# Other places for the products of the maxima, the sums and the tallies in an attention loop

### What is the reference?

```python
def _L0_xattn_ref(q, k, v, Wq, Wk, Wv, bv, Wo, bo):   # 16 heads of 32, B = 4, S = 1024
    ...
    scores = jnp.einsum('bhsd,bhtd->bhst', qh, kh) * scale
    mask = jnp.triu(jnp.ones((Sq, Sq), dtype=bool), k=0).at[0, 0].set(False)
    scores = jnp.where(mask, -jnp.inf, scores)
    probs = jax.nn.softmax(scores, axis=-1)
    out = jnp.einsum('bhst,bhtd->bhsd', probs, vh)
    ...
x = x + _L0_xattn_ref(_layernorm(x, axis=-1), ctx_1024, ctx_1024, ...)
x = x + _L0_ffn_ref(_layernorm(x, axis=-1), ...)
```

### Which lines change?

The orders `FIRST` and `LATE`, the division `SHARE` (per group 6, 8, 8, 7, 11, 8 chunks before, and 5, 7, 9, 9, 10, 8 after) and the places `TALLY_AFTER` get other values. `invert` is split into `turn_sums` (the transpose of the sums) and the rest, and the places of these two, of the reading of the tallies and of the multiplication become pairs of group and number of the maximum that they stand before: the transpose moves from the start of the second group to the fifth maximum of the first, the rest of the inversion to the sixth place of the second group, the tallies' reciprocal from the fourth to the sixth place of the first group, and the multiplication from the start of the third group to its sixth place. ScalarE's copy of the share moves from ahead of step 5 to behind its last exponential.

```diff
--- before.py
+++ after.py
@@ -949,12 +949,12 @@
     UNIT0 = [sum(UNITS[:k]) for k in range(NS + 1)]
     DIAG = [k for k, (sh, j) in enumerate(STEPS) if P * j >= CH * sh]
 
-    FIRST = [(1, 0), (3, 1), (3, 2), (0, 2), (0, 3), (2, 3), (1, 2), (0, 0), (3, 0), (3, 3), (0, 1), (2, 2), (1, 3),
-             (1, 1), (2, 0), (2, 1)]
-    LATE = [(0, 5, 1), (1, 6, 0), (2, 7, 1), (1, 7, 0), (3, 4, 0), (2, 5, 0), (0, 4, 1), (1, 6, 1), (3, 5, 1),
-            (2, 4, 0), (3, 7, 1), (1, 7, 1), (2, 6, 0), (3, 4, 1), (2, 7, 0), (1, 5, 1), (2, 5, 1), (2, 6, 1),
-            (0, 5, 0), (3, 7, 0), (3, 5, 0), (0, 4, 0), (1, 4, 0), (2, 4, 1), (1, 4, 1), (0, 6, 1), (3, 6, 1),
-            (0, 7, 0), (0, 6, 0), (3, 6, 0), (1, 5, 0), (0, 7, 1)]
+    FIRST = [(0, 1), (1, 1), (3, 3), (0, 3), (1, 0), (3, 0), (0, 0), (2, 1), (2, 2), (0, 2), (1, 3), (2, 3), (3, 1),
+            (3, 2), (1, 2), (2, 0)]
+    LATE = [(2, 4, 1), (1, 5, 0), (3, 7, 0), (3, 6, 0), (0, 7, 1), (0, 6, 1), (2, 6, 1), (3, 4, 0), (3, 4, 1),
+            (2, 6, 0), (0, 6, 0), (3, 5, 0), (2, 5, 0), (3, 5, 1), (2, 5, 1), (1, 4, 1), (3, 6, 1), (0, 4, 0),
+            (1, 5, 1), (1, 7, 0), (2, 4, 0), (2, 7, 0), (3, 7, 1), (1, 4, 0), (1, 6, 1), (0, 4, 1), (2, 7, 1),
+            (0, 5, 0), (1, 7, 1), (1, 6, 0), (0, 7, 0), (0, 5, 1)]
     CHUNKS = [(h, i, 0, (i + 1) * P, True) for h, i in FIRST]
     EARLY = len(CHUNKS)
     for h, i, diag in LATE:
@@ -976,9 +976,11 @@
     FIRST_SUM = min(k for k in range(BASE, NS) if k not in JOINED or k == LAST)
 
     TURN_SLOT = 2
-    RECIP_SLOT = 3
+    TURN_SUMS_AT, INVERT_AT, TALLY_READ_AT, MULTIPLY_AT = (0, 4), (1, 5), (0, 5), (2, 5)
     SPREAD_SLOT = 4
-    TALLY_AFTER = {(7, 3): 3, (8, 1): 1, (9, 3): 2, (10, 0): 2, (11, 1): 1, (11, 3): 2, (0, 1): 1, (0, 3): 1, (1, 0): 3}
+    KEEP_SHARE_AT = (5, 3)
+    TALLY_AFTER = {(7, 1): 1, (7, 2): 1, (7, 3): 1, (9, 1): 1, (9, 3): 5, (11, 2): 1, (11, 3): 2, (0, 2): 1,
+                   (1, 0): 3}
 
     def summed_alone(it, k):
 
@@ -994,8 +996,8 @@
 
         return half_no(it, half) + 2
 
-    SHARE = [[2, 1, 3, 0, 0, 0, 0, 0], [1, 2, 1, 1, 1, 0, 0, 2], [2, 1, 1, 0, 1, 1, 0, 2], [2, 0, 1, 0, 1, 1, 2, 0],
-             [2, 0, 0, 0, 2, 0, 2, 5], [1, 1, 1, 3, 0, 0, 0, 2]]
+    SHARE = [[1, 1, 2, 0, 0, 0, 1, 0], [3, 1, 0, 1, 1, 0, 1, 0], [0, 1, 1, 1, 1, 1, 1, 3], [1, 0, 1, 0, 1, 1, 3, 2],
+            [2, 0, 0, 0, 1, 1, 1, 5], [1, 1, 1, 1, 3, 0, 0, 1]]
 
     def portions(g, chunks):
         return SHARE[g] if chunks else [0] * (2 * HG)
@@ -1501,7 +1503,7 @@
                     dve.tensor_tensor(w_lo[i][:], w_raw[:, i], w_hi[:, i].bitcast(F32),
                                       ALU.subtract).then_inc(w_lo_done, 1)
 
-                def invert(it, half):
+                def turn_sums(it, half):
 
                     n = half_no(it, half)
                     if half == 0:
@@ -1510,6 +1512,9 @@
                         dve.wait_ge(step_done, it * NS + NS)
                     dve.transpose(d_t[:, half].rearrange("p b c -> p (b c)"),
                                   d_sb[:, half] if half == 0 else bank[:, DB]).then_inc(d_turned, 1)
+
+                def invert(it, half):
+                    n = half_no(it, half)
                     dve.wait_ge(d_turned, n + 1)
                     dve.reciprocal(r_t[:, half], d_t[:, half, :, 0]).then_inc(inverted, 1)
                     if it > 0:
@@ -1649,18 +1654,23 @@
                         if it == NIT - 1 and g == 4:
                             dve.wait_ge(step_done, it * NS)
                             router.vector_tiles(dve)
-                        if g == 2 and it > 0:
-                            multiply(it)
                         if g == 3 and it == 0:
+                            turn_sums(0, 0)
                             invert(0, 0)
-                        if g == 1 and it > 0:
-                            invert(it - 1, 1)
-                        if g == 0 and it == NIT - 1:
-                            invert_tally(it)
-                        for at, n in enumerate(range(BEFORE[it, g], BEFORE[it, g] + TAKES[it][g])):
-                            if g == 0 and at == RECIP_SLOT and it > 0:
+                        taken = range(BEFORE[it, g], BEFORE[it, g] + TAKES[it][g])
+                        assert all(at <= PER[part] for part, at in (TURN_SUMS_AT, INVERT_AT, TALLY_READ_AT, MULTIPLY_AT))
+                        for at in range(PER[g] + 1):
+                            if (g, at) == TURN_SUMS_AT and it > 0:
+                                turn_sums(it - 1, 1)
+                            if (g, at) == INVERT_AT and it > 0:
+                                invert(it - 1, 1)
+                            if (g, at) == TALLY_READ_AT and it > 0:
                                 invert_tally(it)
-                            maximum(n)
+                            if (g, at) == MULTIPLY_AT and it > 0:
+                                multiply(it)
+                            if at < len(taken):
+                                maximum(taken[at])
+                turn_sums(NIT - 1, 1)
                 invert(NIT - 1, 1)
                 router.vector(dve)
                 experts.vector(dve)
@@ -1780,11 +1790,13 @@
                                 take(it - 1, 1)
                             if k == 6 and it == 0:
                                 take(it, 0)
-                            if k == 5 and it > 0:
+                            if (k, -1) == KEEP_SHARE_AT and it > 0:
                                 keep_share(it)
                             for u in range(UNITS[k]):
                                 if it > 0 or (k, 0) not in AHEAD:
                                     exponential(it, k, u)
+                                if (k, u) == KEEP_SHARE_AT and it > 0:
+                                    keep_share(it)
                                 of = it if k in GROUPS[0] else it + 1
                                 if 0 < of < NIT:
                                     for _ in range(TALLY_AFTER.get((k, u), 0)):
@@ -1920,6 +1932,8 @@
                             n += 1
                         if ahead:
                             score(at, *ahead[i])
+                    if g == 1 and SPREAD_SLOT == 2 * HG and it > 0:
+                        spread_share(it)
 
                 def split_product(out, lhs, rhs, ks):
 
```

### Where does the old version spend its time?

The page is one execution under the profiler, slowest core; times in us unless marked ns, Lnnn a source line. Parts: engine busy times, 40 slices in busy tenths (PEclk is TensorE's granted clock), DMA queues, the critical chain, the costliest instruction groups (busy, mean ns, idle before and its releaser), DMA issues.

```text
span 1153.5 us, 27580 instructions
## 1 busy us (share of the span) xinstructions
PE 1092.2 (95%) x10364; PEld 753.3 (65%) x10364; DVE 855.0 (74%) x2214; ACT 708.5 (61%) x1564; POOL 504.8 (44%) x330
## 2 busy tenths in 40 slices
PE   7999999999899999999999999998999998988896
PEld 6787888888555555555555555554588887875454
DVE  7756776665687777778777777777298887667777
ACT  4322222222788888888888888889644444556675
POOL 1000000010776778776677776667366560000234
PEclk9999999999999999999999999999999999999899
DMA  8979897769754446664445666431399994762767
GB/s 293 322 261 290 293 324 271 253 232 247 202 116 116 110 110 147 148 147 102 109 109 123 147 148 132 106 80 57 112 319 295 308 337 145 235 201 86 260 206 244
DMA packets 167619, 223.35 MB, mean 194 GB/s; under 512 B 10688, under 2 KB 95168, under 8 KB 167488
## 3 DMA queue, kind: packets, MB, share of 16 engines
q1 hardware_dynamic: 167488, 221.62, 65.5%
HBM read 143.69 MB, written 77.63 MB: 192 GB/s over the span
## 4 chain that ended last, share of the span: by engine, by line
PE 73%; ACT 10%; DVE 6%; issue 5%; DMA 4%; SPq 1%; DVEq 0%; ACTq 0%; POOL 0%; POOLq 0%
PE p_bank L1886 10%; PE p_bank L1863 9%; PE p_bank L1928 7%; PE p_bank L1930 7%; PE p_bank L1929 7%; PE p_bank L1832 6%; ACT p_t L1731 6%; PE p_bank L868 4%; ACT kept_scores L1709 3%; PE p_bank L1902 3%; PE p_bank L351 3%; PE p_bank L353 3%; PE p_bank L352 3%; PE p_bank L844 3%; PE p_bank L390 2%
## 5 line engine op out<-in xcount | busy, mean ns | idle before, releaser
L1731 ACT ACTIVATE p_t<-p_bank 128x512 f32<-128x512 f32 (+1 forms) x608 | 313.5, 582 | 77.8 <-PE p_bank L1863 74.2
L1832 PE MATMUL p_bank<-k_stack,q_stack 96*128 96x512 f32 (+3 forms) x768 | 241.7, 368 | 11.7 <-ACT p_t L1731 11.3
L1863 PE MATMUL p_bank<-q_stack,k_stack 97*128 97x512 f32 (+3 forms) x768 | 227.3, 362 | 14.2 <-DVE mx_e L1561 5.8
L1418 POOL TENSOR_TENSOR p_sum<-p_sum,p_t 128x2048 f32<-128x2048 f32 x45 | 206.5, 4590 | 25.7 <-ACT p_t L1731 25.7
L1832 PEld LDWEIGHTS p_bank<-k_stack,q_stack 96*128 96x128 f32 x768 | 135.7, 189 | 88.4 <-issue 40.3
L1561 DVE CUSTOM_DVE_ANT_0 tried<-p_bank,ban 128x256 bf16<-128x256 f32 (+3 forms) x272 | 126.2, 486 | 73.2 <-PE p_bank L1832 73.2
L1863 PEld LDWEIGHTS p_bank<-q_stack,k_stack 97*128 97x128 f32 x768 | 133.1, 189 | 63.1 <-DVE mx_e L1561 21.1
L1564 DVE TENSOR_REDUCE mx_ab<-p_bank 128x1 f32<-128x512 f32 x256 | 164.3, 684 | 0.0
L1886 PE MATMUL p_bank<-p_t,v_tile 128*32 128x512 f32 (+3 forms) x1536 | 153.1, 492 | 0.9 <-POOL p_t L1399 0.9
L1709 ACT ACTIVATE kept_scores<-kept_scores,mx_neg 128x128 f32<-128x128 f32 (+1 forms) x240 | 133.6, 565 | 0.5
L1561 DVE CUSTOM_DVE_ANT_0 kept_scores<-p_bank,ban 128x128 f32<-128x128 f32 (+1 forms) x240 | 104.5, 481 | 32.3 <-PE p_bank L1832 32.1
(11 more groups left out here) (151 smaller groups left out, 2148.6 us busy)
## 6 DMA issues: line engine op xcount, KB each, us to landing
q_stack<-q_hi SPq DMA_DIRECT2D x64, 256.0 KB, 6.5
k_stack<-k_hi SPq DMA_DIRECT2D x30, 512.0 KB, 10.1
x_in<-in_x SPq DMA_DIRECT2D x8, 1024.0 KB, 9.7
x_t<-in_x_t SPq DMA_DIRECT2D x8, 1024.0 KB, 8.5
k_hi<-k_hi_s SPq DMA_DIRECT2D x8, 1024.0 KB, 5.7
k_lo<-k_lo_s SPq DMA_DIRECT2D x8, 1024.0 KB, 7.7
v_rows<-v_out SPq DMA_DIRECT2D x8, 1024.0 KB, 7.7
q_hi<-q_hi_s SPq DMA_DIRECT2D x8, 1024.0 KB, 4.3
```

The lines of the kernel that those rows point to most:

```text
L1418: pool.tensor_tensor(p_sum[:, :, CH - w:CH], first, pt[:, k % SLOTS_P, :, 0:w], ALU.add).then_inc(joined, 1)
L1731: act.activation(pt[:, k % SLOTS_P, u * m:(u + 1) * m, 0:w], bank[:, RINGS["score", n][0], 0:m * w].rearrange("p (m w) -> p m w", m=m), AC ...
L1832: pe.matmul(bank[:, to, 0:w], qs[it % SLOTS][0:R, i * P // CH, h, i * P % CH:i * P % CH + P], ks[it % SLOTS][0:R, h, t0:t0 + w], start=Tru ...
L1863: mm = pe.matmul(bank[:, to, h % m * w:(h % m + 1) * w], ks[slot][0:R + 1, h, j * P:(j + 1) * P], qs[slot][0:R + 1, sh, h, CH - w:CH], sta ...
```

### How long did it take before?

| | us |
|---|---|
| median of 3 runs | 1159.22 (1159.09 to 1165.17) |
| profiled execution | 1155.3, its span 1153.5 |
| TensorE busy | 1092.2 (95%) |
| VectorE busy | 855.0 (74%) |
| ScalarE busy | 708.5 (61%) |
| GpSimd busy | 504.8 (44%) |

### Faster or slower?

The edit saved 4.3% of the run time.

The changed kernel takes 1109.68 us (median of 4 runs, 1108.03 to 1119.04) where the kernel before took 1161.69 us beside it: a ratio of 0.957, interval 0.950 to 0.963, 52 us less. The profiled execution has a span of 1106.3 us for 1153.5.

The account below looks back on a forecast made before the run. The prediction held that no engine is full and the order of the work bounds the round. 0.5 us a round on 15 rounds, 7.5 us, from 1159.2 gave about 1152 us, range 1137 to 1167.

Parts of the forecast that it names:

- the new places of the tallies: Attention loop: tallies about 0.3 us less in the first group, five in a row in the fifth; counted as nothing.
- the gain of the first three of a round's six groups: First groups of a round: a third of TensorE's 1.5 us wait goes, 0.5 us a round, 7.5 us on 15 rounds.
- VectorE's blocks: VectorE, where TensorE waits for it: 1.74 us inversion cut in two and put later, multiplication behind five maxima; no separate size.
- The way to the other side: Fourth group: two more products and tallies before exponentials lengthen ScalarE's 2.0 us wait by a quarter; about 1167 us, slower 0.27.
- one row of waits for ScalarE: TensorE's weight loads in the attention loop waited 17.6 us in 300 us for ScalarE's exponentials, 2.0 us a round.

### Why was the prediction wrong?

The forecast was about 1152 us, a gain of 7.5 us; the kernel took 1109.7 us, a gain of 52. The direction was right and the size was off by a factor of seven. Two terms of its sum failed: the new places of the tallies (ScalarE's sums over the kept scores of the early products) were put at nothing, without a reason, and the gain of the first three of a round's six groups at a third of what came.

**The main cause.** The largest part of the gain comes from ScalarE's order, by the new places of the tallies. With their old places put back alone, the changed kernel took 1151.4 us, so 42 of the 52 us hang on them; the new places alone, in the kernel before, brought 22 us (1138.1 us). One spot carries about half of it, 23 us: with only the five tallies behind step 9 split up again (two there, two behind the first exponential of step 10, one in step 11) the kernel took 1132.5 us, and the fifth group of a round went from 5.37 to 6.79 us, as long as before the change (6.80). While these five run, TensorE multiplies the values and makes no scores, so ScalarE has nothing else to do: the tallies end just when the next scores do, and cost nothing. Split up, three of them stand between the exponentials of steps 10 and 11, whose banks the next products need: ScalarE first idled 1.43 us, then TensorE waited 0.52 and 0.31 us for it, and it reached the next values 1.40 us later.

**The second cause, the division of the products.** With the old division put back alone the kernel took 1145.1 us, 35 us more, and four fifths of that lie in the first two groups, 1.74 of 2.16 us a round, where TensorE again waited for the maxima of the early products. The forecast named this wait, and the mechanism is right, but of the 1.5 us that the weight loads waited for these maxima in a round it took a third as the gain of the first groups. The wait went to 0.4 us a round, and the first three groups became 1.46 us shorter (3.88, 5.66 and 5.94 us to 3.64, 4.88 and 5.50). That term was sized at a third of what these groups gained.

**Where the forecast would have looked right.** The change without the new places of the tallies took 1151.4 us, 11 us less than the kernel before, near the forecast of 7.5 us, which counted nothing for the tallies. Had it been measured so, the number would have been right by luck: the first three groups gained 1.46 us a round, three times the forecast, and the last three lost 0.83 us.

**VectorE's blocks.** The forecast put the gain down in part to the inversion, 1.74 us whole, cut in two and put later, and to the later multiplication. These places, with the place of ScalarE's copy of the share, cost 10 us when the old ones were put back alone (1119.4 us), in groups 2 and 3. They help, and are a small part. The order of the products was worth 12 us (1122.2 us).

**The way to the other side.** It said that two more products in the fourth group and the tallies in front of its exponentials would lengthen the wait for ScalarE. With the old tallies and the new division that came: the fourth group took 6.44 us, 0.67 more than before the change. With the new places it took 5.73, and the waits for ScalarE ended instead of growing. In the kernel before, the new places alone made this group 0.52 us shorter (5.77 to 5.25). Two things moved for it: three tallies that had stood together behind step 7 now stand singly among its exponentials, and the one in step 8 went into step 9. Which of them did it was not run by itself. The price named for this way was not worked out right either: a quarter of a wait of 2.0 us is 0.5 us a round, which would only cancel the early gain; 1167 us needs twice that.

**How the trace was read.** The forecast took one row of waits for ScalarE, 17.6 us in 300 us. The weight loads alone had three such rows, 31.1 us together, or 3.5 us in each round of 33.9 us, against 1.5 us for the early maxima, and the matmuls themselves stood 8.4 us of that stretch for the same engine. The larger wait was in the trace, and the change gave other places to nine of the 16 tallies of a round on the engine that caused it. ScalarE's timeline around one group would have shown the idle time before the exponential of step 10 (0.95 us in the kernel before) and the tallies behind it.

TensorE's busy share would not have helped. The Trainium skill, Perfetto Trace Analysis, section Identifying the Most-Contended Engine, says that the busy share of matmuls is a bad measure of how near the limit a kernel is, and names the busy share of weight loads among the better ones. The traces agree: matmuls were busy 95% of the span before and 96% after, though the span fell by 4%, while weight loads went from 65% to 69%.

**What stays open.** Whether the division works by the number of products in the first two groups or by their spacing among the scores was not separated. Why the parts are worth more together is shown only in part: with the old order of the products the five tallies behind step 9 are wider and take 2.8 us instead of 2.3. In the kernel before with the new places alone TensorE still waited 0.58 us behind them, and the fifth group took 6.34 us, not 5.37. The rest is argued: once one engine's waits are gone, the other's become the end of the same stretch.

### What carries over to other kernels?

In this kernel three engines feed each other through shared banks, in order, and the place of a piece of filler work mattered more than its length. Put such a piece where its engine waits for the others anyway, as far as it fits in there (here five tallies of 2.3 us in all, in the time of the values, 1.42 us a round), not between pieces that give banks back. Before pricing a change, gather all rows of waits by the engine that causes them, without adding a matmul's wait to that of its own weight load, and look at that engine's timeline in the group where the pieces move. When several places are moved at once, put each back alone and compare the groups of a round: here most of what a part did showed in a few groups, although the times of the parts do not add up (42, 10, 35 and 12 us put back alone, 52 together).
